# An attention kernel's first batch reordered, and a normalisation's moments taken a batch sooner

### Which function is being tuned?

```python
x = layer_norm(hidden_states, ln1_w, ln1_b)
q = (x @ q_w + q_b)                       # 16 heads of 16
k = (encoder_hidden_states @ k_w + k_b)
v = (encoder_hidden_states @ v_w + v_b)
scores = einsum('bhqd,bhkd->bhqk', q, k) / 4, masked
out = softmax(scores) @ v
hidden = out @ cproj_w + cproj_b + hidden_states
y = layer_norm(hidden, ln2_w, ln2_b)
return hidden + gelu(y @ fc_w + fc_b) @ proj_w + proj_b
```

### What was edited?

V tiles of batch 0 get their own list and six banks of S instead of one; the transposed x and the queries stand between K units; slot 0's keys come back in two parts, the first (chunks 0 and 1) before the queries are stored; SyncE no longer writes the constant rows, ScalarE's queue does, ahead of slots 1 and 2 and of the context of batch 1; the rest of x is loaded behind those. ScalarE's zeroing of the key slots begins before the first context split. VectorE takes the mask's scale first and the mask rows after x's moments, and its memsets later. TensorE's first score steps wait for fewer things. The moments and root over the token tiles of batches 0 to 5 (12 instead of 14) go to groups 5 and 8 of the batch before the last.

```diff
-HEAD_X = ["v0", "v1", "v2", "xt", "q"] + [f"v{t}" for t in range(3, KT)]
+HEAD_V = list(range(KT))
+HEAD_BANKS = [0, 1, 2, 3, 0, 1, 2, 3, 0, 4, 5, 4, 5]
+SOONER = 2
...
-        HEAD = TOK - QT
+        HEAD = TOK - 2 * QT
...
+        def fill_sooner(eng):
+            for part in range(PARTS - 1):
+                eng.dma_start(kst_d[part::PARTS, 0, :, 0:SOON],
+                              k_scr[0, 0, part % 2, 0:HALF, 0:SOON].rearrange("(p j) t -> p j t", j=NJ)
+                              ).then_inc(sooner_in, 16)
...
                 eng.wait_ge(mask_out, 16)
-                eng.wait_ge(ones_in, 16 * 6)
+                eng.wait_ge(kst_zeroed, SLOTS * NJ)
...
             sp.dma_start(w_qc_s[:], w_qc).then_inc(wqc_in, 16)
-            load_ctx(sp, 0, 3)
-            sp.dma_start(hid[:, 2 * QT:TOK, :], x[2 * QT:TOK].rearrange("n p d -> p n d")).then_inc(xrest_in, 16)
...
-            for c in range(CH):
-                store_k(0, 0, c)
-            sp.wait_ge(pads_set, 3)
-            sp.wait_ge(kst_zeroed, SLOTS * NJ)
-            constant_rows()
-            store_q(0)
-            fill_ready(sp, 0, 0)
-            fill_k(sp, first, 0, 0, [0, 1])
+            store_k(0, 0, 0)
+            store_k(0, 0, 1)
+            store_k(0, 0, 2)
+            sp.wait_ge(kst_zeroed, SLOTS * NJ)
+            k_landed(sp, SOONER)
+            fill_sooner(sp)
+            store_k(0, 0, 3)
+            store_q(0)
+            sp.wait_ge(mask_out, 16)
+            fill_mask(sp, first, 0, 0)
+            k_landed(sp, CH)
+            fill_k(sp, first, 0, 0, SOON)
             sp.wait_ge(pads_set, 3)
+            sp.wait_ge(q_out, 32)
+            fill_q(sp, first, 0, 0)
...
+            zero(0)
             act.wait_ge(mask_in, 16)
             nc.scalar.activation(mk_f, mk_u, ACT.Copy).then_inc(mask_steps, 1)
             high(0)
+            zero(1)
             high(1)
-            for c in range(2, CH):
-                high(c)
-            zeros = qst_d.rearrange("p s j q -> p (s j q)")[:, 0:KP]
-            for s in range(SLOTS):
-                for j in range(NJ):
-                    nc.scalar.activation(kst[:, s, j, :], zeros, ACT.Copy).then_inc(kst_zeroed, 1)
-            for c in range(CH):
-                next_ctx(1, c)
-            fill_ready(act, 0, 0)
-            fill_k(act, first, 0, 0, [2])
-            fill_q(act, first, 0, 0)
-            fill_mask(act, first, 0, 0)
+            high(2)
+            zero(2)
+            high(3)
+            for i in range(3, SLOTS * NJ):
+                zero(i)
+            act.wait_ge(kst_zeroed, SLOTS * NJ)
+            constant_rows(act)
             first_fill(act, 0, 1)
+            next_ctx(1, 0)
+            next_ctx(1, 1)
             first_fill(act, 0, 2)
+            next_ctx(1, 2)
+            next_ctx(1, 3)
+            act.dma_start(hid[:, 2 * QT:TOK, :], x[2 * QT:TOK].rearrange("n p d -> p n d")).then_inc(xrest_in, 16)
...
-                if b == B - 1 and g == 4:
-                    dve.wait_ge(first.h_steps, ONE + B - 1)
+                if b == B - 2 and g == 5:
+                    dve.wait_ge(first.h_steps, ONE + B - 2)
                     moments(first, 0, HEAD, 0)
-                if b == B - 1 and g == 5:
+                if b == B - 2 and g == 8:
                     dve.wait_ge(first.var_done, 1)
                     inverse_root(rs_rows(rs, 0, HEAD), first.rstd_steps, HEAD)
...
-                pe.wait_ge(peak_taken, len(HEAD_MAX))
-                pe.wait_ge(u_taken, len(HEAD_K))
-                pe.wait_ge(xb_taken, len(HEAD_X))
+                if i < 2:
+                    pe.wait_ge(peak_taken, len(HEAD_MAX) - 1 + i)
+                else:
+                    pe.wait_ge(u_taken, len(HEAD_K))
+                    pe.wait_ge(xb_taken, len(HEAD_V))
...
             k_unit(0, 0, 0)
             v_unit(0)
+            v_unit(1)
             k_unit(0, 0, 1)
-            v_unit(1)
+            v_unit(2)
             k_unit(0, 0, 2)
-            v_unit(2)
+            v_unit(3)
+            xt_unit(0, 0)
             k_unit(0, 0, 3)
-            xt_unit(0, HEAD_X.index("xt"))
+            v_unit(4)
             pe.wait_ge(wqc_in, 16)
-            q_unit(0, HEAD_X.index("q"))
+            q_unit(0, 1)
             for c in range(CH):
                 k_unit(0, 1, c)
-                v_unit(3 + c)
-            v_unit(7)
+                v_unit(5 + c)
+            pe.wait_ge(ones_in, 16 * 6)
+            pe.wait_ge(sooner_in, 16 * (PARTS - 1))
+            pe.wait_ge(xb_taken, 9)
             max_unit(0, 0, 0, 0)
```

More of the change, by code:

```diff
@@ L161, in v_use @@
 def v_use(b, kt):
-    return HEAD_X.index(f"v{kt}") if b == 0 else u_use(b - 1, group_of(V_AT, kt // 2))
+    return HEAD_V.index(kt) if b == 0 else u_use(b - 1, group_of(V_AT, kt // 2))
 def rows_use(b, s):
@@ L305, in build @@
             sem, ("u_ready", "u_taken", "xb_ready", "xb_taken", "peak_ready", "peak_taken"))
+        hx_ready, hx_taken, sooner_in = map(sem, ("hx_ready", "hx_taken", "sooner_in"))
         ONE = 1
@@ L352, in x_bank @@
         def x_bank(b):
-            return (XB, xb_ready, xb_taken) if b == 0 else (U, u_ready, u_taken)
+            return (XB, hx_ready, hx_taken) if b == 0 else (U, u_ready, u_taken)
         def v_wait(eng, head, later, b, kt):
@@ L369, in load_ctx, with fill_k @@
                           ).then_inc(ctx_in[c], 16)
-        def fill_k(eng, s_, b, s, parts):
+        def fill_k(eng, s_, b, s, first_key=0):
             rows_ = slice(HALF * (s % 2), HALF * (s % 2 + 1))
-            for part in parts:
-                eng.dma_start(kst_d[part::PARTS, s, :, 0:LK],
-                              k_scr[bass.ds(b, 1), s // 2, part % 2, rows_, 0:LK].rearrange("o (p j) t -> (o p) j t", j=NJ)
+            for part in range(PARTS - 1):
+                eng.dma_start(kst_d[part::PARTS, s, :, first_key:LK],
+                              k_scr[bass.ds(b, 1), s // 2, part % 2, rows_, first_key:LK].rearrange("o (p j) t -> (o p) j t", j=NJ)
                               ).then_inc(s_.slot_in[s], 16)
+        SOON = T0[SOONER] * P
+        def fill_sooner(eng):
+            for part in range(PARTS - 1):
+                eng.dma_start(kst_d[part::PARTS, 0, :, 0:SOON],
+                              k_scr[0, 0, part % 2, 0:HALF, 0:SOON].rearrange("(p j) t -> p j t", j=NJ)
+                              ).then_inc(sooner_in, 16)
         def fill_q(eng, s_, b, s):
@@ L392, in fill @@
         def fill(eng, s_, b, s):
-            fill_k(eng, s_, b, s, range(PARTS - 1))
+            fill_k(eng, s_, b, s)
             fill_q(eng, s_, b, s)
@@ L421, in first_fill, with constant_rows @@
             fill(eng, first, b, s)
+        def constant_rows(eng):
+            for r0 in (0, HALF):
+                eng.dma_start(kst_d[r0 + MASKROW:r0 + MASKROW + 1, :, :, LK:KP].rearrange("p s j t -> p (s j) t"),
+                             ones[0:1, 0:KP - LK].unsqueeze(1).broadcast_to([1, SLOTS * NJ, KP - LK])).then_inc(ones_in, 16)
+                eng.dma_start(kst_d[r0 + MAXROW:r0 + MAXROW + 1, :, :, :].rearrange("p s j (n t) -> p (s j n) t", t=P),
+                             ones[1:2, 0:P].unsqueeze(1).broadcast_to([1, SLOTS * NJ * KT, P])).then_inc(ones_in, 16)
+                eng.dma_start(qst_d[r0 + MASKROW:r0 + MASKROW + 1, :, :, :].rearrange("p s j (n t) -> p (s j n) t", t=P),
+                             ones[1:2, 0:P].unsqueeze(1).broadcast_to([1, SLOTS * NJ * QT, P])).then_inc(ones_in, 16)
         @block.sync
@@ L445, in first_rows @@
                 send_rows(first, b, s)
[L447 to L454, removed]
             sp.dma_start(w_raw, w_kv).then_inc(wkv_in, 16)
@@ L458, in _ @@
             sp.dma_start(hid[:, 0:2 * QT, :], x[0:2 * QT].rearrange("n p d -> p n d")).then_inc(x_in, 16)
-            load_ctx(sp, 0, 1)
-            load_ctx(sp, 0, 2)
+            for c in range(1, CH):
+                load_ctx(sp, 0, c)
             sp.dma_start(w_qc_s[:], w_qc).then_inc(wqc_in, 16)
-            load_ctx(sp, 0, 3)
-            sp.dma_start(hid[:, 2 * QT:TOK, :], x[2 * QT:TOK].rearrange("n p d -> p n d")).then_inc(xrest_in, 16)
+            sp.wait_ge(mask_steps, 3)
+            sp.dma_start(some_scr.rearrange("o b -> b o"), some_b[:, 1:2]).then_inc(some_out, 16)
             sp.wait_ge(mask_steps, 4)
-            sp.dma_start(some_scr.rearrange("o b -> b o"), some_b[:, 1:2]).then_inc(some_out, 16)
             sp.dma_start(mask_scr, mk_f).then_inc(mask_out, 16)
@@ L517, in _ @@
                 sp.wait_ge(pads_set, 12)
-                constant_rows()
+                constant_rows(sp)
                 sp.wait_ge(ones_in, 16 * 12)
@@ L680, in load_mlp, with zero @@
                 act.dma_start(pj_raw[:], pj).then_inc(pjw_in, 16)
+            zeros = qst_d.rearrange("p s j q -> p (s j q)")[:, 0:KP]
+            def zero(i):
+                nc.scalar.activation(kst[:, i // NJ, i % NJ, :], zeros, ACT.Copy).then_inc(kst_zeroed, 1)
             act.wait_ge(cols_in, 16)
```

(68 more changed lines are left out.)

### What did one profiled run look like?

The page is one execution under the profiler, slowest core; times in us unless marked ns, Lnnn a source line. Parts: engine busy times, 40 slices in busy tenths (PEclk is TensorE's granted clock), DMA queues, the critical chain, the costliest instruction groups (busy, mean ns, idle before and its releaser), DMA issues.

```text
span 701.9 us, 16718 instructions
## 1 busy us (share of the span) xinstructions
PE 659.9 (94%) x7026; PEld 468.4 (67%) x7026; DVE 372.2 (53%) x786; ACT 441.7 (63%) x469; POOL 124.5 (18%) x102
## 2 busy tenths in 40 slices
PE   3758999999999999999999999999999789998997
PEld 3645667666666666667666666666666445797897
DVE  6744655654455445543654464546453631667663
ACT  4505767767776777777667766776677769512320
POOL 7232031203120321033003300230000801011010
PEclk9889999999999999999999999999999989999999
DMA  9777484548365736573557356645444400000001
GB/s 304 216 268 249 168 271 146 192 169 269 121 223 171 249 112 232 179 229 117 226 194 235 123 214 200 220 147 202 154 165 179 204 3 1 1 31 16 16 31 34
DMA packets 51113, 113.76 MB, mean 162 GB/s; under 512 B 6874, under 2 KB 40018, under 8 KB 49754
## 3 DMA queue, kind: packets, MB, share of 16 engines
q1 hardware_dynamic: 40520, 80.56, 34.3%
q10 hardware_dynamic: 10514, 32.08, 12.3%
HBM read 65.30 MB, written 47.06 MB: 160 GB/s over the span
## 4 chain that ended last, share of the span: by engine, by line
PE 85%; ACT 5%; DVE 4%; DMA 3%; SPq 1%; issue 1%; ACTq 0%; DVEq 0%
PE O L1209 27%; PE U L1129 21%; PE S L1202 18%; PE S L1129 5%; ACT pr L637 3%; PE U L1315 3%; PE O L1315 3%; PE S L1190 2%; PE U L1251 2%; PE U L1179 2%; ACT kst L693 2%; DMA cT<-in_ctx_t 1%; DMA kst<-mask_scr 1%; DVE g_lo L967 1%; DMA q_scr<-qpart 1%
## 5 line engine op out<-in xcount | busy, mean ns | idle before, releaser
L637 ACT ACTIVATE pr<-S 128x1024 f32<-128x1024 f32 x416 | 396.5, 1027 | 175.3 <-PE S L1202 175.2
L1209 PE MATMUL O<-pr,vsl 128*17 128x256 f32 x3328 | 211.7, 383 | 0.0
L1202 PEld LDWEIGHTS S<-qst,kst 64*128 64x128 f32 x1664 | 110.5, 187 | 81.8 <-issue 44.1
L1202 PE MATMUL S<-qst,kst 64*128 64x256 f32 x1664 | 147.2, 302 | 10.3 <-DVE mx L839 6.4
L1209 PEld LDWEIGHTS O<-pr,vsl 128*17 128x17 f32 x3328 | 81.5, 97 | 83.9 <-issue 17.2
L839 DVE TENSOR_REDUCE mx<-S 128x4 fp32r<-128x1024 f32 x64 | 77.8, 1216 | 36.2 <-PE S L1190 36.0
L554 POOL CAST c_hi<-cT 128x768 fp32r<-128x768 f32 (+1 forms) x28 | 24.4, 872 | 320.5 <-DMA cT<-in_ctx_t 164.5
L782 DVE TENSOR_SCALAR kpart<-U,cols_s 128x384 fp32r<-128x384 f32 (+1 forms) x60 | 37.6, 626 | 78.0 <-PE U L1129 77.6
L791 DVE TENSOR_TENSOR vsl<-U,rows_s 128x256 f32<-128x256 f32 (+1 forms) x91 | 34.6, 417 | 82.1 <-PE U L1129 81.9
L559 POOL TENSOR_TENSOR c_lo<-cT,c_hi 128x768 fp32r<-128x768 f32 (+1 forms) x32 | 60.9, 1906 | 6.1 <-ACT c_hi L632 3.8
L660 ACT ACTIVATE g<-S,cols_s 128x512 f32<-128x512 f32 x31 | 21.3, 688 | 60.5 <-PE S L1129 53.3
(11 more groups left out here) (126 smaller groups left out, 807.3 us busy)
## 6 DMA issues: line engine op xcount, KB each, us to landing
kst<-k_scr SPq DMA_DIRECT2D x89, 400.2 KB
k_scr<-kpart SPq DMA_DIRECT2D x48, 384.0 KB, 3.5
v_scr<-vsl ACTq DMA_DIRECT2D x8, 1768.0 KB, 6.5
cT<-in_ctx_t ACTq DMA_DIRECT2D x21, 384.0 KB, 4.4
k_scr<-kpart SPq DMA_DIRECT2D x16, 449.0 KB, 2.8
qst<-q_scr SPq DMA_DIRECT2D x87, 64.0 KB
q_scr<-qpart SPq DMA_DIRECT2D x16, 256.0 KB, 2.5
cT<-in_ctx_t ACTq DMA_DIRECT2D x7, 449.0 KB, 4.7
```

The source lines that it names most:

```text
L637: nc.scalar.activation(pr[:, DEEP * ((GROUPS * b + g) % 2) + i, :], S[:, 2 * i:2 * i + 2, :] .rearrange("p a n -> p (a n)"), ACT.Exp).then ...
L1202: last = nc.tensor.matmul(S[:, 2 * i + g_, j * LQ:(j + 1) * LQ], kst[rows_, s, j, kt * P:(kt + 1) * P], qst[rows_, s, j, :], start=True, s ...
L1209: last = nc.tensor.matmul(O[32 * h:32 * h + VW, 0:LQ], vsl[:, par, s, kt, h * VW:(h + 1) * VW], pr[:, buf, h * LQ:(h + 1) * LQ], start=kt ...
```

### How long did it take before?

| | before |
|---|---|
| median of three runs | 706.21 us |
| the profiled execution's own time | 703.68 us |
| its span | 701.9 us |
| granted TensorE clock, mean | 0.983 |
| PE busy | 659.9 us (94%) |
| ScalarE busy | 441.7 us (63%) |
| VectorE busy | 372.2 us (53%) |
| GpSimd busy | 124.5 us (18%) |
| chain of waits | PE 85%, ACT 5%, DVE 4%, DMA 3% |

### Did it help?

Run time went down by 1.0%.

The changed kernel takes 698.31 us (median of four, 697.91 to 699.52) against 706.28 us; ratio 0.990, 95% interval 0.987 to 0.993. That is 8.0 us less where 12.7 were forecast.

A forecast was written before the change was run, and what follows sets the result against it. The prediction took the kernel as bound by TensorE in its batches (94% busy). From 706.2 us it took 6 for the beginning and 7 for the end, gave some 0.3 back to waits, and said 693.5 us, range 689.5 to 698.5.

The forecast's parts named there:

- the end: Last batch: without the root the reduce ends before TensorE needs it; 6.4 us and about half a microsecond of cold stretch: 7.
- the beginning: Before the first scores: queries landed near 34.5 and maxima near 39.5, a gain of about 6 us, estimated.
- The root's new place, a batch sooner: Batch before the last, GpSimd nearly idle: root costs about 2 us of VectorE's idle time, some 0.3 given back to waits.
- TensorE's later start: Start of the kernel: a 1.5 us zeroing ahead of the first context split makes TensorE start about 1.4 us later.
- The queries: Query projection: with K and V work in between it runs near 1.9 us, not 3.75; queries landed near 34.5.
- From queries landed to slot 0 landed: Between queries and maxima: constant rows and key fills leave the way, so 8.7 us should become about 5.
- From maxima to scores: Between 45.54 and 56.88 in the kernel before: the maxima, two reduces and the row transfers were to stay.
- the strongest way to miss: Later start and transfer-engine contention delay batch 0 by 8 us, another stall replaces the last batch's; then 708; slower 0.02.

### Why the forecast had the end right and the beginning wrong

The forecast was 693.5 us, 12.7 less than before: 7 from the end of the program and 6 from its beginning, less 0.3. The changed kernel took 698.31 us, 8.0 less, at the upper edge of the stated range (689.5 to 698.5). The end gave its part, and the beginning nothing that the runs can tell from zero.

**The end: right, and it is the whole effect.** The main cause of the measured gain is that VectorE's reduce in the last batch no longer stands behind a root that GpSimd slows down. With the move of moments and root alone the kernel took 697.15 us (ratio 0.9866), as fast as the whole change within the intervals; with the new beginning alone it took 706.49 us (ratio 1.001). The forecast was 7 us; the traces show 7.75 for the stretch, in which TensorE's wait of 6.44 us and the products at half clock behind it are gone. The forecast had split its 7 us into 6.4 for the wait and half a microsecond for the clock; that split isn't shown, since in another run a wait of 1.42 us in the same place made the stretch only 0.60 us longer. Held apart by an experiment, the mechanism is GpSimd's activity and not the root's size or place: left in the last batch, with GpSimd's splitting of the MLP's weights begun only behind it, the root takes 2.2 us instead of 7.4, and the kernel 698.90 us. Each slowed step of the root took as long as one GpSimd instruction (0.5 us beside casts, 1.2 beside subtractions), as if it waited for a whole one.

The Trainium skill's page "SBUF — State Buffer", section "Who interferes with whom", says that VectorE and GpSimd share a pair of ports as an exclusive lock, held for a whole instruction, and that a VectorE instruction with two SBUF inputs contends with a GpSimd instruction that reads SBUF. The trace agrees, with 1.19 to 1.23 us for steps of 14 columns and two inputs that take 0.17 alone. The root's first two steps, which have one input, took 0.50 and 0.54 us beside the casts; no run here shows why these were slowed too.

**The root's new place, a batch sooner: right.** The root was to cost about 2 us of VectorE's idle time there and 0.3 us of waits. It took 2.2 us there, at 0.17 a step, and the milestones slip by 0.05 us in that batch.

**TensorE's later start: right.** A zeroing ahead of the first context split was to move its start by 1.4 us; it went from 10.25 to 11.68.

**The queries: 1.8 us too optimistic.** They were to be landed near 34.5 and landed by 36.3, where 36.83 was the time before. TensorE waited 2.90 us for the normalised x, the products behind the wait ran at half clock, the projection took 2.60 us and not 1.9, and the stores were issued at 31.96. In another run of the same beginning the projection took 1.89 us and the stores went out at 30.51; slot 0 landed at 45.8 all the same.

**From queries landed to slot 0 landed, 8.7 us down to about 5: this step failed.** A slot is the keys, queries and mask rows of four heads, and the first matrix products on it (the maxima) wait until it has landed. The step took 8.8 us, from 36.3 to 45.1, and the maxima began at 45.13 where 39.5 was forecast. The forecast took the issues ahead of the query fills for the cost, and the change removed issues. The transfers were the cost. The query fills were issued by 38.9 and landed 6.2 us later, beside slot 1's fills, two context chunks and the second half of K on the same transfer engines, which were busy 0.97 of their time between 40 and 45 us. With slot 1's fills and those context chunks made to wait for slot 0, the same step took about 4 us (queries landed by 36.3, slot 0 at 40.1), the maxima began at 40.19 and the kernel took 692.86 us. With only the context out of the way the maxima began at 44.60, so slot 1's fills are the main part. Against the old beginning with the same end (697.15 us, ratio 0.9866, against 0.9822) the new beginning with that wait is worth 3 to 4 us of the 6 that the forecast gave it. The change doesn't have this wait.

The Trainium skill's page "DMA: Bandwidth & Descriptors", section "Issuing engines are not separate DMA queues", says that transfers run on the same 16 engines whichever engine starts them. The run agrees: holding back ScalarE's queue brought SyncE's fills in 5 us sooner.

**From maxima to scores, 11.3 us that were to stay: better, then lost.** The maxima began at 45.13 and the scores at 54.30, 9.2 us later, as the first step no longer waits for the last of the four maxima. But the exponentials began at 58.38: ScalarE's queue held slot 2's fills, which waited until 51.8 for K stores, the last of which took 10.6 us to land, and behind them three loads that the change had put there. The forecast named contention on the transfer engines as the strongest way to miss and gave it too little weight. With the loads of batch 1's context and of the rest of x issued before 19 us again, the first exponential began at 55.61 and the kernel took 695.06 us; with three of those loads sent later and from SyncE's queue instead of ScalarE's it began at 57.28 and the kernel took 695.57 us.

**The base: one trace stood for the rest.** The forecast started from the profiled execution of before, which took 703.68 us where the median is 706.3. In two further traces with that same beginning the scores began at 60.22 and 59.18, not at 56.88: the maxima came at 46.6 and 45.6, TensorE stayed at half clock between 45 and 60, and the eight row transfers were issued over 11.1 us instead of 8.9. The first turn of O shows the same: 78.20 us in the first trace and 80.39 and 81.48 in the other two with the old beginning, 79.94 and 80.10 in two with the new one. So the 1.7 us that the two first traces lay apart in the beginning are within the scatter of single executions; the new beginning timed alone against the kernel before put the difference at 0 to 0.2% longer.

What isn't shown: how much each of the changes in the beginning (banks, order of units, fetch in two parts) brings by itself, whether the early loads and the wait of slot 1 add up, and what the wait of slot 1 would bring to the old beginning; none was tried.

### What carries over to other kernels?

Before a transfer is started sooner or issues are saved, look at the busy share of the transfer engines in that window. Here it was near 1.0, and holding back what was needed later was worth 5.5 us, where sending sooner what was needed first had been worth nothing. Loads belong into windows where the transfer engines are idle, and an engine that computes next should not have a queue of issues ahead of its work that wait on transfers. Small VectorE operations that take several times their usual time point to GpSimd working beside them; move one of the two, and check in the trace that the steps fall back.

### What did the runs show of the hardware?

- VectorE steps of 14 columns took 0.17 us alone, 0.50 to 0.54 us beside GpSimd casts of 0.57 us, and 1.19 to 1.23 us beside GpSimd subtractions of 1.24 us.
- Three query fills of 64 KB landed about 2 us behind their last issue when no other slot's fills stood beside them (transfer engines 0.68 busy in that time), and over 6 us behind it beside another slot's fills, issued from another queue (0.94 busy).
- Three K stores of 384 KB, issued from 38 to 39 us on, landed in 3.3 us (median) when the other slot's fills were sent only from 40.1 us on, and in 9.2 us when these fills were sent from 36.3 us on and two context chunks from 41.35 us on.
- Executions of the kernel before spread from 703.56 to 707.91 us, and between three traces with the same code in the beginning the first scores moved by 3.3 us.
- The projection of the queries, eight matrix products, took 1.89 us in one run of the changed beginning and 2.60 us in another, with a granted clock of 1.00 and 0.65 between 25 and 30 us. TensorE's idle time in front of the transposes of x doesn't decide it alone: it was 2.04 us in the first and 2.90 in the second, but two more runs with 2.90 and 2.91 us of it took 1.89 us, and one with 2.21 took 2.60.
